# A softmax whose bounds on row maximum and row sum are taken by reductions over pairs

**Profile.** The page is one execution under the profiler, slowest core; times in us unless marked ns, Lnnn a source line. Parts: engine busy times, 40 slices in busy tenths (PEclk is TensorE's granted clock), DMA queues, the critical chain, the costliest instruction groups (busy, mean ns, idle before and its releaser), DMA issues.

```text
span 907.1 us, 17346 instructions
## 1 busy us (share of the span) xinstructions
PE 880.9 (97%) x5072; PEld 777.7 (86%) x5072; DVE 649.3 (72%) x1259; ACT 441.2 (49%) x1221; POOL 493.8 (54%) x442
## 2 busy tenths in 40 slices
PE   7798999999999999999999999999999999999887
PEld 6687989889898988989898988989898898989775
DVE  5867868767676867767686876767686776769574
ACT  4545535454452546355453545446254635536642
POOL 1237646555564655556464655556465555646870
PEclk9799999999999999999999999999999999999999
DMA  9443645352726334362724435272643536252402
GB/s 254 76 89 74 124 88 95 62 91 73 112 52 114 77 75 93 63 99 52 134 57 91 90 62 92 72 113 52 111 80 72 96 62 100 52 139 49 127 12 82
DMA packets 422786, 79.57 MB, mean 88 GB/s; under 512 B 405616, under 2 KB 409712, under 8 KB 422768
## 3 DMA queue, kind: packets, MB, share of 16 engines
q1 hardware_dynamic: 422768, 79.34, 44.5%
HBM read 60.43 MB, written 18.87 MB: 87 GB/s over the span
## 4 chain that ended last, share of the span: by engine, by line
PE 89%; DVE 4%; ACT 2%; POOL 2%; issue 1%; SPq 1%; DMA 0%; DVEq 0%; POOLq 0%
PE bank L814 76%; PE bank L843 6%; PE bank L844 6%; PE bank L805 1%; DVE stats L1321 1%; POOL acc L552 1%; DVE acc L1304 0%; SPq L338 0%; ACT xT L583 0%; DVE raw L1336 0%; DVE shift L1327 0%; ACT scores_area L782 0%; POOL qkT L471 0%; DMA raw<-in_ctx 0%; POOL pT L477 0%
## 5 line engine op out<-in xcount | busy, mean ns | idle before, releaser
L814 PE MATMUL bank<-wvT,ctxT 128*128 128x256 f32 x1536 | 187.2, 283 | 0.2 <-DVE attn_sum L1069 0.2
L814 PEld LDWEIGHTS bank<-wvT,ctxT 128*128 128x128 f32 x1536 | 185.6, 192 | 0.5 <-DVE attn_sum L1069 0.4
L814 PE MATMUL bank<-xT,wqT 128*128 128x512 f32 x768 | 184.0, 396 | 1.9 <-POOL wkT L465 1.5
L814 PE MATMUL bank<-ctxT,wkT 128*128 128x512 f32 x768 | 180.0, 390 | 0.0
L814 PEld LDWEIGHTS bank<-xT,wqT 128*128 128x128 f32 x768 | 145.8, 192 | 32.4 <-DVE scores_area L1043 1.7
L814 PEld LDWEIGHTS bank<-ctxT,wkT 128*128 128x128 f32 x768 | 144.6, 188 | 30.0
L814 PE MATMUL bank<-woT,attnT 128*128 128x512 f32 x720 | 166.4, 390 | 0.0
L1022 DVE TENSOR_TENSOR qkT<-bank,qkT 128x512 fp32r<-128x512 f32 x128 | 86.2, 683 | 101.5 <-ACT qkT L583 101.5
L814 PEld LDWEIGHTS bank<-woT,attnT 128*128 128x128 f32 x720 | 134.1, 188 | 27.1
L626 ACT ACTIVATE scores_area<-scores_area,neg_max 128x128 f32<-128x128 f32 x256 | 99.5, 391 | 41.2 <-DVE neg_max L1052 41.0
L583 ACT ACTIVATE qkT<-bank 128x512 fp32r<-128x512 f32 x128 | 75.7, 592 | 82.0 <-PE bank L814 79.3
(11 more groups left out here) (83 smaller groups left out, 1308.3 us busy)
## 6 DMA issues: line engine op xcount, KB each, us to landing
blocked_probs<-rows SPq DMA_DIRECT2D x64, 256.0 KB, 2.0
pT_f<-blocked_probs SPq DMA_DIRECT2D x256, 64.0 KB, 2.6
raw<-in_L_xattn_w_k SPq DMA_DIRECT2D x64, 128.0 KB, 3.1
raw<-in_L_xattn_w_v SPq DMA_DIRECT2D x64, 128.0 KB, 3.1
raw<-in_L_xattn_w_q SPq DMA_DIRECT2D x64, 128.0 KB, 3.1
raw<-in_L_xattn_w_out SPq DMA_DIRECT2D x128, 64.0 KB, 2.4
acc<-in_x SPq DMA_DIRECT2D x4, 512.0 KB, 5.8
pos<-in_L_xattn_position_bias SPq DMA_DIRECT2D x16, 128.0 KB, 2.1
```

The source lines that it names most:

```text
L814: last = nc.tensor.matmul(bank, stationary[s], moving[t], start=(m == 0), stop=(m == n - 1))
```

**Timings so far.**

| | before |
|---|---|
| time, median of 3 runs | 909.17 us (908.75 to 910.0) |
| profiled execution, its own time | 908.94 us |
| span of the profile | 907.1 us |
| TensorE matmuls busy | 880.9 us (97%) |
| VectorE busy | 649.3 us (72%) |
| GpSimd busy | 493.8 us (54%) |
| ScalarE busy | 441.2 us (49%) |
| chain that ended last | PE 89%, DVE 4%, ACT 2%, POOL 2% |

**Reference program.**

```python
def _L0_xattn_ref(hidden_states, key_value_states, attention_mask, position_bias, ln_weight, w_q, w_k, w_v, w_out):
    x = _rmsnorm(hidden_states, ln_weight)
    h_q = (x @ w_q.T).reshape(b, lq, H, DH)
    h_k = (key_value_states @ w_k.T).reshape(b, lk, H, DH)
    h_v = (key_value_states @ w_v.T).reshape(b, lk, H, DH)
    score = jnp.einsum('bqhd,bkhd->bhqk', h_q, h_k)
    score = score + position_bias[None]
    score = jnp.where(m, score, -jnp.inf)
    score = jax.nn.softmax(score, axis=-1)
    score = jnp.where(m, score, 0.0)
    attn = jnp.einsum('bhqk,bkhd->bqhd', score, h_v).reshape(b, lq, H * DH)
    return hidden_states + attn @ w_out.T

x = x + jnp.tanh(g_xattn[0]) * _L0_xattn_ref(_layernorm(x, axis=-1), ctx_4096, ...)
x = x + jnp.tanh(g_ffn[0]) * _L0_ffn_ref(_layernorm(x, axis=-1), ...)
```

**Change tried.** The row maxima and row sums get a second column beside each value, which GpSimd fills once, at the start, with the bound. The operations that took the minimum or maximum with a constant become reductions over the pair of value and bound. VectorE waits once, before the first scores, for the two fills.

```diff
-        found_max = sb("found_max", [P, B], F32)
+        found_max = sb("found_max", [P, B, 2], F32)
-        sums = sb("sums", [P, B], F32)
+        sums = sb("sums", [P, B, 2], F32)
...
+            nc.gpsimd.memset(found_max[:, :, 1], LEAST_MAX).then_inc(bounds_set, 1)
+            nc.gpsimd.memset(sums[:, :, 1], LEAST_SUM).then_inc(bounds_set, 1)
...
                         last = nc.scalar.activation(probs[:, b, :], probs[:, b, :], ACT.Exp,
-                                                    bias=neg_max[:, b:b + 1], accum_out=sums[:, b:b + 1])
+                                                    bias=neg_max[:, b:b + 1], accum_out=sums[:, b, 0:1])
...
-                    nc.vector.tensor_reduce(found_max[:, cols], probs[:, cols, :], mybir.AxisListType.X,
+                    nc.vector.tensor_reduce(found_max[:, cols, 0], probs[:, cols, :], mybir.AxisListType.X,
                                             ALU.max, negate=True).then_inc(max_found, 1)
                     dve.wait_ge(max_found, 2 * head + half + 1)
-                    nc.vector.tensor_scalar_min(neg_max[:, cols], found_max[:, cols],
-                                                LEAST_MAX).then_inc(max_ready, 1)
+                    nc.vector.tensor_reduce(neg_max[:, cols], found_max[:, cols, :], mybir.AxisListType.X,
+                                            ALU.min).then_inc(max_ready, 1)
...
-                nc.vector.tensor_scalar_max(safe_sums[:, cols], sums[:, cols], LEAST_SUM).then_inc(sums_safe, 1)
+                nc.vector.tensor_reduce(safe_sums[:, cols], sums[:, cols, :], mybir.AxisListType.X,
+                                        ALU.max).then_inc(sums_safe, 1)
...
             split_lo(pro, ("Q", 0, 1))
+            dve.wait_ge(bounds_set, 2)
             add_half, maximum = score_steps(pro, 0, 0, 0)
```

More of the change, by code:

```diff
@@ L216, in flamingo_layer @@
         evacuated = sem("evacuated")
+        bounds_set = sem("bounds_set")
         ctx_landed = [sem(f"ctx_landed{b}") for b in range(B)]
```

**Predicted.** The prediction took TensorE to bound the kernel, with VectorE's saving acting only in TensorE's gaps beside the softmax: 909.2 - 0.3 = 908.9 us, range 907.5 to 910.0.

**After the run.** Change in run time: -0.38%.

The kernel got faster: 906.67 us (median of 7 runs, 905.24 to 908.29) against 910.0 us for the kernel before (7 runs, 908.75 to 912.04). The ratio is 0.9962, with a 95% interval of 0.9947 to 0.9977. In a second set of runs it was 0.9974 (0.9962 to 0.9985).

The account below looks back on a forecast made before the run.

Parts of the forecast that it names:

- TensorE bounds the kernel, and no wait for the softmax is left between 140 and 830 us: Where most softmaxes run: TensorE busy 360.00 of 360.00 and 330.00 of 330.00 us, VectorE some 72%; nothing left to remove.
- The old bounds are dear because they wait inside for GpSimd, and reductions won't: Softmax bounds on VectorE: medians 0.79 and 0.86 us, up to 2.0 us; reductions taken at about 0.2 us.
- 80 us were forecast from medians: VectorE's busy time: some 64 x (0.6 + 0.65) = 80 us saved of 649.
- Of 6.1 us of gaps beside the softmax, 0.3 us are won, as most belong to projections and weights: TensorE's gaps, 3.5 us at 60 to 140 us and 2.6 us at 830 to 870 us: 0.3 us won.
- the delay of 3 us in the last heads: Last heads: reordered VectorE and GpSimd bring late splits to TensorE some 3 us later, 912 us; chance of slower 0.04.

**Why the prediction was wrong.**

The prediction was no measurable change, 908.9 us with 907.5 to 910.0 as its range, and a gain of 0.3 us; the time was 906.67 us against 910.0 us, and 907.13 against 909.79 us in the second set of runs. **The cause of the gain is the softmax of one head, the second and last one ahead of the loop:** there the short bounds close 1.55 us of waits of GpSimd for VectorE, and the loop is entered sooner. With the reductions in that head alone the kernel took 907.78 against 910.10 us (ratio 0.9974), as with the whole change run again (0.9974); with the reductions in the other 31 heads it took 0.9994 of the time before, an interval that includes 1.

"The entry" is here the time from the start of GpSimd's last low part of key weights, near 68 us, to the loop's first value projection on TensorE, near 102 us. "Short" and "long" are the bounds as reductions and as operations with a constant.

- **"TensorE bounds the kernel, and no wait for the softmax is left between 140 and 830 us": right.** The loop took 728.73 to 728.80 us in every kernel profiled, with VectorE's bounds long or short. With short bounds in all heads but the second VectorE was busy for 584.3 us, some 65 us less than before, and that bought nothing that the runs could tell.
- **"The old bounds are dear because they wait inside for GpSimd, and reductions won't": right.** Their means were 0.71 and 0.77 us before and are 0.16 and 0.15 us after. The busy time of VectorE fell by 69.9 us, where 80 us were forecast from medians. With minimum and maximum taken between two tensors, no constant and no reduction, the median was 0.79 us again and the ratio 1.0000. The Trainium skill, page "SBUF — State Buffer", section "Who interferes with whom", says that VectorE and GpSimd share one pair of SBUF ports under an exclusive lock, which operations with a constant and operations with two SBUF inputs may need and `tensor_reduce` on trn2 never does. The three forms measured here (constant, two tensors, reduction) agree, at medians of 0.79, 0.79 and 0.16 us for the bound of the maximum.
- **"Of 6.1 us of gaps beside the softmax, 0.3 us are won, as most belong to projections and weights": this step failed.** No row stood behind the 0.3 us. The gap at the loop's entry, 1.14 us in the profile before, is ended by a split of the projections, but the chain behind that split goes back through ScalarE's copies and VectorE's weight transposes to GpSimd, and there to the second head's softmax. GpSimd and VectorE waited for each other in turn: two bounds of 1.22 and 1.57 us held by GpSimd's work, and then 0.25, 0.98 and 0.32 us in which GpSimd stood idle for VectorE. The change closes these 1.55 us, and the entry takes 33.0 us where it took 34.65 to 35.5 us. That is 1.6 to 2.5 us, five to eight times the 0.3 us counted.
- **The gap was also read too small, since TensorE's clock was not counted.** In every profile with long bounds in that head, the granted clock fell once at this place to its lower level, 0.50. Either that was between 68 and 73 us, behind a wait of 1.50 us for weights: 24 matmuls then took 7.30 us instead of 5.73 and used up part of the later wait, of which 1.14 us were left. Or it was behind the later wait, which was then 2.7 us. The first profile held the cheaper of the two. With short bounds the clock stayed up in three of four profiles, and a wait of 1.1 us was left. In the fourth the same matmuls took 7.27 us and filled that wait, so that the entry was no longer: 33.00 us.
- **The clock is not the cause of the difference.** In the first pair of profiles TensorE's wait at the entry hardly changes, 1.14 and 1.09 us, and the slow matmuls make up nearly all of the 1.62 us. But from GpSimd's key weights to ScalarE's last copy ahead of the loop's first scores it took 15.84 to 15.86 us in all five profiles with long bounds and 14.18 to 14.23 us in all four with short ones, whether the clock had fallen by then or not.
- **Of the first pair's 3.7 us of span (907.1 and 903.4 us), 2.1 us are not the change.** The profile before began its key weights 1.19 us later, with the granted clock at 0.50 between 40 and 45 us where the other had 0.64, ahead of any softmax; over all profiles this start lay between 66.1 and 67.9 us with long bounds and between 66.7 and 68.0 us with short ones. The 0.95 us between the epilogue's value projection and the last projection vary as well: 28.2 us was seen with either kind of bound, 29.0 us with the reductions, 29.4 and 29.5 us without them. (So the delay of 3 us in the last heads, which the prediction held possible, didn't come either.) What is left, the entry's 1.62 us, is the change. Over many runs the whole change gave 2.7 us (907.13 against 909.79); a part of a microsecond between this and the profiled entries, 1.6 to 2.5 us, is within the intervals and stays open.
- **That GpSimd's lateness is enough to lose the gain was shown by delaying GpSimd:** four idle additions of 1.86 us in all ahead of the second head's normalization, with no bound over 0.17 us, brought the entry to 35.64 us and the ratio to 0.9993. A VectorE that is late while GpSimd is on time was not run, so that the link leads through GpSimd rests on this run and on the chain in the traces.
- **The two added fills cost nothing that the runs could tell:** with the layout, the fills and the wait alone the ratio was 1.0002 (0.9991 to 1.0012).

**What to carry to other kernels.**

A tiny VectorE instruction whose duration varies from 0.15 to 2 us was here waiting inside for GpSimd. A reduction over an adjacent pair computed the same minimum, maximum or product without that wait, and it paid where the two engines hand work to each other on the path that sets the end. Look for such a place at the edges, not in the steady loop: here one head of 32 carried the whole gain, and the eight short shifts of the last norm (minus mean times inverse deviation), taken by reductions over pairs too, gave twice as much (ratio 0.9944 alone, 0.9920 with the change). When a wait of TensorE is priced, follow the engine that ended it back through its own queue, look whether slow matmuls ahead of it hide a part of it, and add the matmuls that run at the lower clock behind it.

**What the runs showed of the hardware beyond that.**

A waiting VectorE instruction is not always served at the next end of a GpSimd instruction. In the kernel with the layout alone, the shift of the last norm that began at 864.98 us stayed out for 2.90 us, while GpSimd ran four additions back to back of some 1.25 us each and one of 1.05 us behind them; it ended only where GpSimd itself had a gap. In the first profiles of the kernel before and of the changed kernel, and with GpSimd delayed, the same instruction took 0.67 or 0.68 us among the same additions, and from the first matmul of the last projection to the end it was 46.4 or 46.5 us, where the other seven profiles without the reduction have 48.8 to 48.9. In the changed kernel it began 3.12 us after the start of the first of these additions when it took 0.68 us (861.97 against 858.85), and just as long after it in the second profile, where it took 2.93 us (863.76 against 860.64); what decides it was not found.

TensorE's granted clock fell to the lower level in some stretches behind waits of 1.5 us, and in others it didn't: behind the same wait of 1.50 us near 68 us it read 0.50 to 0.59 between 69 and 72 us in four profiles, and 1.00 in the other eight, the changed kernel and the one with the layout alone among them. Behind the later wait it fell in all four profiles where that was 2.7 to 2.9 us.
